# A graph kernel whose edge and node preparation become one block, with casts on ScalarE and a three-part bf16 lookup

## The diff under test

The edge and the node preparation become one block. Casts, the magnitude of the distances and the square of the distance to the window's middle go to ScalarE; the edge part's other VectorE operations stand between the pieces of the bin counting. The node loads go to four buffers, which lie in the storage of the comparison pieces. The adapted table is split once into three bf16 parts and the lookup yields all three; the node features are split by taking the upper halves of their f32 words. The counting of doubles is put between the node steps, one distance after every third step. `x_mult` gets a column of ones, so that one product gives features and factor. In the diff, lines are left out at "...".

```diff
@@ -138,18 +138,22 @@
         PIECES = [(CHUNK_ENDS[n // 2] + (n % 2) * ((CHUNK_ENDS[n // 2 + 1] - CHUNK_ENDS[n // 2]) // 2),
                    CHUNK_ENDS[n // 2 + 1] if n % 2 else (CHUNK_ENDS[n // 2] + CHUNK_ENDS[n // 2 + 1]) // 2) for n in range(2 * CHUNKS)]
         PIECE = max(b - a for a, b in PIECES)
+        MIDDLE = (P - 1) / 2
+        LOADS = 4
+        XW = MW + 1
...
+        zrow = after_pieces(0, [LOADS, NS], I32).rearrange("p (s e) -> p s e", s=LOADS)
+        x_mult = after_pieces(LOADS * NS, [LOADS, NODE_TILES, XW], F32).rearrange("p (s a f) -> p s a f", s=LOADS, a=NODE_TILES)
+        onehot_at = LOADS * (NS + NODE_TILES * XW)
+        onehot = after_pieces(2 * onehot_at, [2, NS], BF16).rearrange("p (s e) -> p s e", s=2)
+        whole_at = onehot_at + NS
+        whole_size = 2 * PARTS * NODE_TILES * MW
+        whole = after_pieces(whole_at, [whole_size], F32).rearrange("p (s r a f) -> p s r a f", s=2, r=PARTS, a=NODE_TILES)
+        halves = equal[:, 2 * whole_at:2 * (whole_at + whole_size)].rearrange("p (s r a f h) -> p s r a f h", s=2, r=PARTS, a=NODE_TILES, h=2)
+        parts = after_pieces(2 * (whole_at + whole_size), [2 * NODE_TILES * WW], BF16).rearrange("p (s a r f) -> p s a r f", s=2, a=NODE_TILES, r=PARTS)
...
+            def load_nodes(n):
+                s = n % LOADS
+                sp.dma_start(zrow[:, s, :], t["z"][n * NS:(n + 1) * NS].partition_broadcast(P)).then_inc(nodes_in[s], 16)
+                sp.dma_start(x_mult[:, s, :, :].rearrange("p a f -> p (a f)"),
+                             t["x_mult"][n * NS:(n + 1) * NS, :].rearrange("(p a) f -> p (a f)", a=NODE_TILES)).then_inc(nodes_in[s], 16)
+            def store_nodes(n):
+                sp.wait_ge(parts_ready, n + 1)
+                sp.dma_start(t["window_rows"][n * NS:(n + 1) * NS, :].rearrange("(p a) f -> p (a f)", p=P),
+                             parts[:, n % 2, :, :, :].rearrange("p a r f -> p (a r f)")).then_inc(parts_out[n % 2], 16)
             sp.dma_start(src_i[:], t["src"]).then_inc(src_in, 16)
-            sp.dma_start(src_flat[:], flat(t["src_flat"])).then_inc(src_flat_in, 16)
-            sp.dma_start(dst_flat[:], flat(t["dst_flat"])).then_inc(dst_flat_in, 16)
             sp.dma_start(dst_i[:], t["dst"]).then_inc(dst_in, 16)
             sp.dma_start(c["cw_all"][:], t["dist"]).then_inc(dist_in, 16)
+            sp.dma_start(src_flat[:], flat(t["src_flat"])).then_inc(src_flat_in, 16)
+            for dst, src in ((embT[:], t["embT"]), (adaptT[:], t["adaptT"]), (emb[:], t["emb"]),
+                             (z_hl[:], t["z"].rearrange("(h l) -> h l", l=LOW))):
+                sp.dma_start(dst, src).then_inc(consts_in, 16)
             sp.wait_ge(zero_weights, 1)
...
+            sp.wait_ge(cast, 4)
+            sp.dma_start(flat_src, flat(t["dst_flat"])).then_inc(dst_flat_in, 16)
             sp.wait_ge(ids_ready, 1)
             sp.dma_start(flat(t["ids16"][0]), hi16).then_inc(out, 16)
             sp.wait_ge(ids_ready, 2)
             sp.dma_start(flat(t["ids8"]), lo8[:]).then_inc(out, 16)
+            sp.wait_ge(piece_counted, 2 * CHUNKS)
+            load_nodes(0)
+            load_nodes(1)
             sp.wait_ge(ids_ready, 3)
             sp.dma_start(flat(t["ids16"][1]), dst16).then_inc(out, 16)
-            sp.wait_ge(consts_in, 16 * 14)
+            for n in range(2, LOADS):
+                load_nodes(n)
+            for n in range(STEPS):
+                store_nodes(n)
+                if n + LOADS < STEPS:
+                    sp.wait_ge(onehot_ready, n + 1)
+                    sp.wait_ge(node_step, 2 * n + 1)
+                    load_nodes(n + LOADS)
+            sp.wait_ge(consts_in, 16 * 18)
             sp.wait_ge(out, 16 * (CHUNKS + 3))
+            for s in range(2):
+                sp.wait_ge(parts_out[s], STEPS // 2 * 16)
         @block.gpsimd
         def _(pool):
             nc.gpsimd.iota(c["iota_p"][:], pattern=[[0, 1]], base=0, channel_multiplier=1).then_inc(iotas, 1)
             nc.gpsimd.iota(c["iota_row"][:], pattern=[[1, P]], base=0, channel_multiplier=0).then_inc(iotas, 1)
...
-            st.then(v.tensor_copy(bin_low[:], srcs))
-            settle()
-            for n, (a, b) in enumerate(PIECES):
+            v.tensor_scalar(high_i[:], flat_src, 10, None, ALU.arith_shift_right).then_inc(shifted, 1)
+            v.tensor_scalar(low_i[:], flat_src, 7, BIN_LOW - 1, ALU.arith_shift_right, ALU.bitwise_and).then_inc(shifted, 1)
+            def count_piece(n):
+                a, b = PIECES[n]
                 def own(buffer):
                     return buffer[:, a * TILES:b * TILES].rearrange("p (g k) -> p g k", k=TILES)
+                v.wait_ge(cast, 2)
                 if n >= 2:
                     v.wait_ge(piece_counted, n - 1)
                 for m in range(BIN_HIGH):
-                    st.then(v.tensor_scalar(equal[:, n % 2, 0:b - a, m, :], own(bin_high), float(m), None, ALU.is_equal))
+                    st.then(v.tensor_scalar(pieces[:, n % 2, 0:b - a, m, :], own(bin_high), float(m), None, ALU.is_equal))
+                v.wait_ge(cast, 3)
                 for m in range(BIN_LOW):
-                    st.then(v.tensor_scalar(equal[:, n % 2, 0:b - a, BIN_HIGH + m, :], own(bin_low), float(m), None, ALU.is_equal))
+                    st.then(v.tensor_scalar(pieces[:, n % 2, 0:b - a, BIN_HIGH + m, :], own(bin_low), float(m), None, ALU.is_equal))
                 settle()
                 v.sem_inc(piece_ready, 1)
+            count_piece(0)
+            v.wait_ge(cast, 3)
+            v.tensor_scalar(flat_src, flat_src, 7, None, ALU.arith_shift_right).then_inc(shifted, 1)
+            count_piece(1)
+            v.wait_ge(dst_in, 16)
+            v.tensor_copy(base_f[:], dst_i[0:1, :, 0]).then_inc(to_sum, 1)
+            count_piece(2)
+            v.wait_ge(dist_in, 16)
+            dists = c["cw_all"][:].rearrange("p g k -> p (g k)")
+            v.tensor_scalar(inside, dists, CUTOFF, 0.5, ALU.is_lt, ALU.mult).then_inc(inside_ready, 1)
+            count_piece(3)
+            v.wait_ge(magnitude, 1)
+            v.tensor_scalar(dists, dists, CUTOFF, None, ALU.min).then_inc(dist_clamped, 1)
+            v.wait_ge(summed, 1)
+            v.tensor_tensor(apart.rearrange("p (g k) -> p g k", k=TILES), dst_i[:],
+                            ps_base[:, 0:NG].unsqueeze(2).broadcast_to(COLS), ALU.subtract).then_inc(apart_ready, 1)
+            st.then(v.tensor_scalar(c["window_node"][:], ps_base[:, 0:NG], c["iota_pf"][:], None, ALU.add))
+            st.then(v.tensor_copy(base_i[:], ps_base[:, 0:NG]))
+            settle()
+            st.then(v.tensor_scalar(c["block"][:], base_i[0:1, :], 7, None, ALU.arith_shift_right))
+            st.then(v.tensor_scalar(offset_i[:], base_i[:], P - 1, None, ALU.bitwise_and))
+            settle()
+            count_piece(4)
+            st.then(v.tensor_scalar(c["in_first"][:], offset_i[:], c["iota_pf"][:], None, ALU.is_le))
+            st.then(v.tensor_scalar(c["in_next"][:], offset_i[:], c["iota_pf"][:], None, ALU.is_gt))
+            v.wait_ge(squared, 1)
+            st.then(v.tensor_reduce(far[:, 0:1], apart, AX.X, ALU.max))
+            settle()
+            st.then(v.tensor_scalar(far[:, 0:1], far[:, 0:1], float(P // 2) ** 2, None, ALU.is_gt))
+            count_piece(5)
             v.wait_ge(src_flat_in, 16)
-            st.then(v.tensor_scalar(part_i[:], src_flat[:], 7, None, ALU.arith_shift_right))
-            st.then(v.tensor_scalar(src_flat[:], src_flat[:], LOW - 1, None, ALU.bitwise_and))
+            v.wait_ge(squared, 1)
+            st.then(v.tensor_scalar(low_i[:], src_flat[:], 7, None, ALU.arith_shift_right))
             settle()
-            v.tensor_copy(hi16, part_i[:]).then_inc(ids_ready, 1)
-            v.tensor_copy(lo8[:], src_flat[:]).then_inc(ids_ready, 1)
-            v.wait_ge(dst_flat_in, 16)
-            v.tensor_copy(dst16, dst_flat[:]).then_inc(ids_ready, 1)
-
-            v.wait_ge(dst_in, 16)
-            v.tensor_copy(base_f[:], dst_i[0:1, :, 0]).then_inc(base_ready, 1)
+            v.tensor_scalar(src_flat[:], src_flat[:], LOW - 1, None, ALU.bitwise_and).then_inc(ids_split, 1)
+            count_piece(6)
+            v.wait_ge(cosine, 1)
+            st.then(v.scalar_tensor_tensor(dists, dists, 1.0, inside, ALU.add, ALU.mult))
+            count_piece(7)
+            v.wait_ge(consts_in, 16 * 18)
+            st.then(v.tensor_copy(c["powers_bf"][:], c["powers"][:]))
+            st.then(v.tensor_scalar(c["bounds"][:], c["powers"][:], 2.5, None, ALU.mult))
+            st.then(v.tensor_copy(c["z_table"][:], z_hl[:]))
+            split(v, step, st.n, emb[:], rest_e[:], [c["emb_parts"][:, n, :] for n in range(PARTS)])
+            st.n += 5
+            v.wait_ge(adapted_in_psum, 1)
+            st.then(v.tensor_copy(adapted[:], ps_emb[0:Z, 0:G]))
+            settle()
+            split(v, step, st.n, adapted[:], rest_a[:], [adapted_parts[:, n, :] for n in range(PARTS)])
```

(203 more changed lines are left out.)

122 lines of the change are left out of this document (8 added, 114 removed).

## The computation

```python
# layer 0, over 412,500 edges (src, dst) and 12,500 nodes of 48 features
gate = silu(edge_attr @ W1.T + b1) @ W2.T + b2
ei, ej = emb[atom_z[src]], emb[atom_z[dst]]
gate = gate + sum(ei * (ej @ adaptW.T), axis=-1, keepdims=True)
cw = where(distances < 6, 0.5 * (cos(pi * distances / 6) + 1), 0)
mj = node_mult[dst]
msg = gate * h[dst] * (cw * mj)[:, None]
agg = segment_sum(msg, src) / clip(segment_sum(mj, src), 1e-8)[:, None]
x = layernorm(h + layernorm(h + agg) * gamma + beta)
# layer 1
h2 = relu(x @ weight1[r] + bias1) @ weight2[r]          # for each of 8 relations
x = layernorm(x + relu(segment_sum(h2[src, rel] * norm, dst) + bias2))
```

## Where the time went without the edit

| | |
|---|---|
| time, median of 3 runs | 8912.49 us (8908.7 to 8912.51) |
| the profiled execution | 8915.55 us, its span 8913.8 us |
| doubles counted on VectorE (lines 380 to 386) | 99.60 to 120.3 us of the span |
| the block `prepare_nodes` begins | 122.6 us |
| first instruction of the edge block on VectorE | 240.6 us |
| busy up to 122.6 us | VectorE 112.03 us, TensorE 38.84 us, ScalarE 4.27 us |
| last node step's VectorE work in the steady loop, start to next start | 219.48, 223.21, 226.76 us |
| store of one node step | 249 KB; load of one node step 256 KB of types and 100 KB of features |
| TensorE clock granted | 1.00 up to 240.6 us, 0.84 from there to 4650 us, 0.52 after |

### Its profile

One profiled execution on the slowest core, in us unless ns is written; L12 is line 12 of the kernel. 1 busy time (PEld: TensorE's weight loads), 2 busy tenths in 40 slices (PEclk: granted clock), 3 DMA queues, 4 the chain that ended last, 5 costly groups with the idle time before them and its releaser, 6 DMA issues. The chain is left out here.

```text
span 8913.8 us, 167589 instructions
## 1 busy us (share of the span) xinstructions
PE 5207.0 (58%) x47508; PEld 4473.5 (50%) x47508; DVE 5126.5 (58%) x10496; ACT 3649.5 (41%) x7173; POOL 6178.1 (69%) x6478
## 2 busy tenths in 40 slices
PE   3666668888888888888476333333333333333332
PEld 3555557777777777777355333333333333333332
DVE  8766668888888888888695322332332232232233
ACT  0888888888888888888333000000000000000000
POOL 0677777777777777777402777777777777777775
PEclk9888888888888888888697555555555555555555
DMA  3444445555555545555332111111111111111111
GB/s 118 114 108 107 109 110 131 134 133 135 133 132 134 133 133 134 133 133 132 112 114 80 20 20 20 20 20 20 20 20 20 20 20 20 20 20 20 20 20 27
DMA packets 563849, 682.54 MB, mean 77 GB/s; under 512 B 198451, under 2 KB 425419, under 8 KB 562187
## 3 DMA queue, kind: packets, MB, share of 16 engines
q1 hardware_dynamic: 343147, 497.99, 21.4%
q0 software_dynamic: 206848, 162.58, 9.2%
q10 hardware_dynamic: 13728, 20.45, 0.6%
HBM read 565.14 MB, written 115.30 MB: 76 GB/s over the span
## 5 line engine op out<-in xcount | busy, mean ns | idle before, releaser
L2114 POOL DMA_INDIRECT e_rows_of<-h_rows,e_turn_row x3232 | 3051.7, 944 | 1328.5 <-issue 893.5
L802 POOL DMA_INDIRECT sorted_rows<-e_row,e_place x3232 | 3097.5, 958 | 1246.8 <-issue 977.6
L2164 PE MATMUL e_ps_sum<-e_rows_of,e_same 128*128 128x48 f32 x6464 | 1462.3, 413 | 2593.5 <-DMA e_rows_of<-h_rows,e_turn_row 2593.5
L2164 PEld LDWEIGHTS e_ps_sum<-e_rows_of,e_same 128*128 128x128 f32 x6464 | 1409.2, 330 | 2646.7 <-issue 2646.7
L2187 DVE SCALAR_TENSOR_TENSOR agg<-e_ps_sum,in_first,agg 128x48 f32 x404 | 108.0, 267 | 2830.0 <-PE e_ps_sum L2164 2830.0
L2144 ACT ACTIVATE e_turn_row<-row_all 128x8 int32 x400 | 83.4, 209 | 3915.0 <-DMA e_rows_of<-h_rows,e_turn_row 3915.0
L2197 DVE TENSOR_SCALAR e_same<-e_ps_iota,low_all,norm_all 128x128 f32<-128x128 f32 x3232 | 1063.2, 401 | 0.0
L874 PE MATMUL e_ps_gate<-w2b,silu 113*128 113x96 f32 x3232 | 580.3, 338 | 662.8 <-DVE e_row L968 637.5
L814 ACT ACTIVATE e_ps_gate<-e_ps_gate,e_cw_adapt,cw_all 128x48 f32<-128x48 f32 x3232 | 942.6, 372 | 44.7 <-DVE e_cw_adapt L961 42.3
L874 PEld LDWEIGHTS e_ps_gate<-w2b,silu 113*128 113x128 f32 x3232 | 523.0, 243 | 824.1 <-issue 814.7
L938 PE MATMUL e_ps_emb<-e_back,e_in_node 128*128 128x49 f32 x5920 | 711.2, 275 | 0.0
(11 more groups left out here) (208 smaller groups left out, 7619.0 us busy)
## 6 DMA issues: line engine op xcount, KB each, us to landing
e_ids<-ids SPq DMA_DIRECT2D x808, 256.0 KB
e_back<-sorted_rows SPq DMA_DIRECT2D x296, 250.0 KB
e_attr<-in_attr SPq DMA_DIRECT2D x808, 80.0 KB
e_ids<-ids SPq DMA_DIRECT2D x404, 128.0 KB
sorted_rows<-e_row,e_place POOLq DMA_INDIRECT x3232
e_rows_of<-h_rows,e_turn_row POOLq DMA_INDIRECT x3232, 2.4
s_back<-sorted_rows SPq DMA_DIRECT2D x104, 250.0 KB, 2.6
e_window<-window_rows SPq DMA_DIRECT2D x404, 60.8 KB
```

The costliest lines, as they stand in the source:

```text
L802: nc.gpsimd.indirect_dma_start(t["sorted_rows"], bass.IndirectOffsetOnAxis(ap=place[tt.u][:, k:k + 1], axis=0), row[:, tt.u, k, :], None). ...
L2114: nc.gpsimd.indirect_dma_start(rows_of[:, s, k, :], None, t["h2"], bass.IndirectOffsetOnAxis(ap=turn_row[s][:, k:k + 1], axis=0)).then_inc ...
L2164: last = pe.matmul(ps_sum[u % 2][:, 0:H], same[:, u % 2, k, :], rows_of[:, u, k, :], start=(k == 0), stop=(k == TILES - 1))
```

## Forecast, written ahead of the run

VectorE was taken to bound the stretch ahead of the edge block: 84 us edge part + 72 us loop + 4 us end = 160 us instead of 240.6, a gain of 80 us. Predicted 8834 us, range 8812 to 8866.

## Measured

| | before | after |
|---|---|---|
| time, median | 8911.7 us of 4 runs (8908.7 to 8912.51) | 8832.48 us of 4 runs (8831.27 to 8833.14) |
| span of the profiled execution | 8913.8 us | 8829.5 us |
| first instruction of the edge block on VectorE | 240.6 us | 161.2 us |
| from there to the end of the profiled execution | 8673.2 us | 8668.3 us |

The account below looks back on a forecast made before the run.

Parts of the forecast that it names:

- VectorE bounds the stretch before: Ahead of the edge block: VectorE sets the time, almost without a gap to the doubles' end, then busy 79.6 of 118.0 us.
- A step costs VectorE 1.75 us, and VectorE sets the loop: Node loop: four VectorE operations, 1.57 us, with gaps about 1.75 instead of 3.6 us a step; twenty-six make 46 us.
- A store and its return fit in two steps: Node loop: storing a step's parts and getting the buffer back should take no longer than two steps.
- the 1.4 us estimated: Node loop: ScalarE's two copies of 384 and 588 elements, per step, estimated from 2,989 ns for 3,232 elements.
- The doubles cost their full 21 us in the loop: Node loop: counting of doubles keeps its 21 us between steps, so the loop needs about 67 us of VectorE.
- 5 us of waits: Node loop: allowance for waits such as those on stores and their return, bringing the loop to 72 us.
- The edge part up to the loop takes 84 us: Edge part: 99 us on VectorE, less 23.6 us of removed work, plus about 5 us and 3 us, gives 84 us.
- The 5 us of waiting for the first casts: Edge part: VectorE waits about 5 us for ScalarE's first three casts, at 3.0 us each.
- the 3 us for the tables: Edge part: 3 us added for the tables within the 84 us.
- The end of the block costs 4 us: New block's end: 4 us added after edge part and loop, so the block ends at 160 us instead of 240.6.
- Later blocks move forward whole: Blocks after the preparation: bound by their own work, they should start earlier unchanged, at the same granted clocks.
- The way to the other side: Node loop: store, copy and load waits in turn, 6 us a step, plus 20 us from lower edge-pass clock: 8935 us.

## Afterwards

### Why the prediction was right, and where its terms missed each other

The forecast was 8834 us, from a first instruction of the edge block at 160 us; measured were 8832.48 us and 161.2 us. (80.6 us off the old time would be 8832 us; no term stands for the other 2 us.) The main cause of the gain of 79 us is that most of the work of a node step left VectorE: nine operations a step became four. With the new node step alone, in a block of its own behind the old edge preparation, the kernel took 8869.75 us, 41.3 us less than before, and VectorE's busy time in that block fell from 79.6 to 38.4 us. The doubles between the steps bring another 15.5 us (8848.01 us with them behind the loop), and the casts on ScalarE 6.2 us (8838.63 us with all seven back on VectorE). By the start of the edge block these three are 44.1, 14.9 and 6.0 us, together 65.0 of 79.4; each is measured from one side only, so the sum is a guide.

The remaining 14 us were not run alone. The traces offer for them: 8.0 us between the old edge part's last instruction (120.1 us) and the first comparison of node types (128.2 us) in the kernel with the new step alone, of which 2.5 us of small table operations stay; 8.8 us of VectorE operations that vanished from the edge part (the magnitude, one of two reductions, one of the cosine's last two operations); and 3.8 us in which VectorE had waited for counting matmuls between the pieces. Against that stand 4.5 us of new waits and a first shift of 3.2 us instead of 1.84. That makes about 12 us; 2 us are not assigned.

- **VectorE bounds the stretch before.** Right: taking its work away shortened it, by 44.1 us with the new node step alone.
- **A step costs VectorE 1.75 us, and VectorE sets the loop.** This step failed. The four operations overlap and take 1.33 to 1.5 us from start to start, and without the doubles a step takes 2.46 us, in which VectorE is idle for 1.1 us. With the doubles behind the loop and 256 of the 599 KB of a step left out as well, the step fell to 1.81 us and the kernel by 17.1 us; with two load buffers more instead, the kernel fell by 3.2 us, and with two store buffers more, the doubles between the steps, by 1.1 us. So waiting for transfers sets the step. Whether it is the DMA engines' capacity, or the load buffers and the store buffers, which both come free at about this pace, stays open. The Trainium skill, on its page "DMA: Bandwidth & Descriptors", in the section "Latency and other measured facts", says that a transfer's fixed cost is smaller when the memory is less loaded; the trace agrees in direction, 3.8 us for a store among 599 KB a step and 2.4 us among 343 KB, though its queueing is in both.
- **A store and its return fit in two steps.** They did not: a store lands 3.8 us after its issue, behind 1.2 us of copies and 0.3 us of issue, 5.3 us in all against 3.5 us for two of the predicted steps. ScalarE waited 29.1 us for stores in the changed kernel's loop. The old kernel's one wait of 10.6 us for a store behind the bulk loads did go. ScalarE's two copies themselves took 1.2 us a step, less than the 1.4 us estimated.
- **The doubles cost their full 21 us in the loop.** Missed as well, the other way: they cost about 4 us there, since they fill VectorE's waits for loads (26.0 us without them, 9.7 us with them). Steps of 46 us plus 21 us of doubles plus 5 us of waits made 72 us; measured are 62.7 us of steps plus 4 us, 66.7 us. The two errors nearly cancelled. That the sum came out nearly right is luck in this part: it hid a wrong mechanism.
- **The edge part up to the loop takes 84 us.** It took 88.3 us. The 5 us of waiting for the first casts were right (5.8 us), and so were the 3 us for the tables (2.5 us). The sum took off one shift over all edges too many, 1.85 us: five of them run before and five after. The first of them takes 3.2 us now instead of 1.84. Left out were a wait of 2.2 us for TensorE's last counting matmuls, which the index casts had hidden before, and one of 2.3 us ahead of the first comparison of node types, which has to wait until the pieces' storage is free and a load has come. Left out as well, the other way, were the 3.8 us of waits between the pieces that other work now fills.
- **The end of the block costs 4 us.** It costs 6.1 us, for the last stores.
- **Later blocks move forward whole.** Right: 8673.2 us and 8668.3 us of span from the edge block's first instruction on, granted clock 0.84 and 0.85. The loop's 5 us less than forecast paid for the 4 us more of the edge part and the 2 us more of the block's end, and so the total fitted.
- **The way to the other side**, 6 us a step by waits in turn, did not come: with the doubles a step takes 2.62 us ((153.90 - 88.29) / 25).

### What to carry to other kernels

When a loop is made shorter on its busiest engine, price the transfers of a step at the new pace too, and the round of each ring of buffers. Here VectorE's work in a step would have allowed 1.34 us, and with 599 KB to move a step took 2.46 us. Independent work of that engine is then worth more between the steps than behind them, here 15 us of 20. A cast moved to an engine that takes 2.9 us instead of 1.84 us paid only where nobody waited for it: of seven casts worth 12.9 us of VectorE time 6 us were gained, and the first three brought none. And a total that comes out right does not prove its terms: look at each.

### What the runs showed of the hardware that I had not expected

The landing time of one and the same store of 243 KB depends on what moves beside it: 3.8 us with 599 KB a step, 2.4 us with 343 KB. The DMA engines count as 0.82 busy at 226 to 231 GB/s in the node loops without doubles between the steps, while between 6 and 16 us of the old kernel's trace they were fully busy at 431 GB/s; so the busy share alone does not tell the rate that is left. And a longer ring moved a wait rather than removed it: with six load buffers and the doubles behind the loop, VectorE's 26.0 us of waiting for loads became 23.2 us of waiting for ScalarE, which itself waited 32.5 us for stores. Both rings lengthened at once were not tried, so how much of the 2.35 us a step left there is capacity alone stays open.
